# Shared expert of the last two batches and first two combines placed elsewhere in a fused attention and expert kernel

### What does this kernel compute?

```python
xn = _layernorm(x)                            # x: (8, 512, 256)
# attention: 16 heads, keys at distances 0, 1, 2, 4, ..., 256 only
s = (softmax(where(mask, q @ k.T * scale, -inf)) @ v) @ W_proj + b_proj
# experts
sh = gelu(xf @ sw1 + sb1) @ sw2 + sb2         # the shared expert, all tokens
topv, topi = top_k(xf @ gate_w.T + expert_bias, 2)
w = softmax(topv)
routed = sum over the two chosen e of w_e * (gelu(xf @ rw1[e] + rb1[e]) @ rw2[e] + rb2[e])
g = silu(sh + routed)
out = x + s * g
```

### What was edited?

The shared expert of batches 6 and 7 leaves stage b = 1 and is placed among the last batch's scores; its rows go straight into the buffers in which they are combined, with no store to DRAM and no load back. These buffers are those of the score products, so ScalarE waits for the fourth score sum of the last batch. Two read-back buffers change places, since the shared expert's weights live longer. One tile moves from stage b = 3 to stage b = 1. The two `comb` operations of batches 0 and 1 are done by GpSimd.

```diff
--- before.py
+++ after.py
@@ -65,6 +65,8 @@
 
 GS = 3
 OWN = 3
+
+FIRST = 2
 BANKS = 5
 YR = 8
 INV = 8
@@ -152,9 +154,11 @@
     return out
 
 
-TILES_AT = {1: 3, 2: 13, 3: 14, 4: 14, 5: 13, 6: 13}
+TILES_AT = {1: 4, 2: 13, 3: 13, 4: 14, 5: 13, 6: 13}
 INPUTS_AT = {3: 2, 4: 1, 5: 1, 6: 1, 7: 1, 8: 2}
-SHARED_AT = {1: (2, 3, 4, 5, 6, 7)}
+SHARED_AT = {1: (2, 3, 4, 5)}
+
+LATE = (6, 7)
 
 
 def shared(b):
@@ -169,7 +173,8 @@
         main[at:at] = stages
 
     b = B - 1
-    place(("sred", b, HALF), ("gload", 0), ("gload", 1))
+    place(("sred", b, HALF), ("gload", 0), ("gload", 1), *shared(LATE[0]))
+    place(("sred", b, WHOLE + 1), *shared(LATE[1]))
     place(("sred", b, WHOLE + 3), ("gload", 2), ("gsum", 0, 0), ("gsum", 0, 1))
     place(("sred", b, ND - 2), ("gload", 3), ("gsum", 1, 0), ("gsum", 1, 1), ("band",))
     place(("pv", b - 1, ND - 2), ("gload", 4), ("gload", 6), ("gsum", 2, 0), ("gsum", 2, 1))
@@ -379,7 +384,7 @@
 
 
 
-            y = [w1_f[:, 0:2 * TC], w1_f[:, 2 * TC:4 * TC], flat(ys[:]), flat(kslot[:, 0:2]), flat(kslot[:, 2:4])]
+            y = [w1_f[:, 0:2 * TC], flat(ys[:]), w1_f[:, 2 * TC:4 * TC], flat(kslot[:, 0:2]), flat(kslot[:, 2:4])]
             g = [w2_f[:, i * TC:(i + 1) * TC] for i in range(4)] + [xs_f[:, TC:2 * TC], flat(acc[1][:]), prod[0][:], prod[1][:]]
             return (y[b % GS if b < 2 * GS else b - GS].rearrange("p (t k c) -> p t k c", t=TT, k=2), g[b],
                     rows_f[:, C + b * TC:C + (b + 1) * TC])
@@ -423,6 +428,7 @@
         band_cleared, band_made, probs_made, probs_turned, last_made, turned, last_mixed = map(
             sem, ("band_cleared", "band_made", "probs_made", "probs_turned", "last_made", "turned", "last_mixed"))
         added, silu_made = sem("added"), sem("silu_made")
+        first_mixed, first_made = sem("first_mixed"), sem("first_made")
         sh_out = [sem("sh_out0"), sem("sh_out1")]
         xs_in = [sem(f"xs_in{i}") for i in range(XR)]
         y_out = [sem(f"y_out{i}") for i in range(YR)]
@@ -521,7 +527,7 @@
                         m = n - VS
                         sp.wait_ge(*sums(m // NSH, m % NSH + WHOLE))
                     shift(vslots[:, n % VS, :], vbuf[b % 2][:], DIST[i], v_in[n % VS])
-                if kind == "shdn":
+                if kind == "shdn" and a[0] not in LATE:
                     b, j = a
                     drained(sp, ("shdn", b, j))
                     sp.dma_start(shared_b[b, :, 2 * j:2 * j + 2, :], shb[j].rearrange("p (t c) -> p t c", c=C))\
@@ -537,22 +543,28 @@
                     if GS <= b < 2 * GS:
                         assert b - GS < OWN
                         drained(sp, ("gsum", b - GS, 0), ("gsum", b - GS, 1))
+                    if b == 2:
+
+                        drained(sp, ("shup", LATE[1], 0), ("shup", LATE[1], 1))
+                    if b == 3:
+                        drained(sp, ("shdn", LATE[1], 0), ("shdn", LATE[1], 1))
                     if b == 5:
                         drained(sp, ("mix", b, 0), ("mix", b, 1))
                     if b >= 2 * GS:
                         sp.wait_ge(sred_done, B * ND)
                     y, g, xo = comb(b)
                     sp.dma_start(y.rearrange("p t k c -> p (t k c)"), routed_b[b]).then_inc(g_in[b], 16)
-                    sp.dma_start(g, flat(shared_b[b])).then_inc(g_in[b], 16)
+                    if b not in LATE:
+                        sp.dma_start(g, flat(shared_b[b])).then_inc(g_in[b], 16)
                 if kind == "store":
                     b = a[0]
                     g = comb(b)[1].rearrange("p (t c) -> p t c", c=C)
                     if b < B - 1:
-                        sp.wait_ge(o_made, b + 1)
+                        sp.wait_ge(*((first_made, b + 1) if b < FIRST else (o_made, b - FIRST + 1)))
                         sp.dma_start(out_b[b], g).then_inc(o_out, 16)
                     else:
                         for j in range(2):
-                            sp.wait_ge(o_made, b + j + 1)
+                            sp.wait_ge(o_made, b - FIRST + j + 1)
                             sp.dma_start(out_b[b][:, 2 * j:2 * j + 2, :], g[:, 2 * j:2 * j + 2, :]).then_inc(o_out, 16)
             sp.wait_ge(o_out, 16 * (B + 1))
 
@@ -601,6 +613,14 @@
                     src = part[:, 0:TC - DIST[i] // P * C] if i < WHOLE else vslots[:, ring(i, b) % VS, :]
                     dst = flat(acc[b % 2][:])[:, lo // P * C:]
                     pool.tensor_tensor(dst, dst, src, ALU.add).then_inc(pv_added[b % 2], 1)
+                if kind == "comb" and a[0] < FIRST:
+                    b = a[0]
+                    y, g, xo = comb(b)
+                    drained(pool, ("gsum", b, 0), ("gsum", b, 1), ("proj", b, 0), ("proj", b, 1))
+                    pool.wait_ge(xo_in[b], 16)
+                    pool.tensor_tensor(g, g, xnt[:, b, :], ALU.mult).then_inc(first_mixed, 1)
+                    pool.wait_ge(first_mixed, b + 1)
+                    pool.tensor_tensor(g, g, xo, ALU.add).then_inc(first_made, 1)
                 if kind == "band":
                     drained(pool, ("tx", RT - 1))
                     pool.memset(band, 0.0).then_inc(band_cleared, 1)
@@ -655,6 +675,11 @@
                 if kind == "shdn":
                     b, j = a
                     src, free = full(act, stage)
+                    if b in LATE:
+
+                        act.wait_ge(sred_done, (B - 1) * ND + WHOLE)
+                        act.activation(comb(b)[1][:, j * T:(j + 1) * T], src[:], ACT.Copy).then_inc(free, 1)
+                        continue
                     if b:
                         act.wait_ge(sh_out[j], 16 * b)
                     act.activation(shb[j], src[:], ACT.Copy).then_inc(free, 1)
@@ -694,7 +719,7 @@
                     m = a[0]
                     src, free = full(act, stage)
                     if m < 2:
-                        act.wait_ge(sh_out[0], 16 * B)
+                        act.wait_ge(sh_out[0], 16 * (B - len(LATE)))
                     act.activation(hr_t[:, m % 2], src[:, 0:C], ACT.Copy).then_inc(free, 1)
                 if kind == "dn":
                     m = a[0]
@@ -702,7 +727,7 @@
                     if m >= YR:
                         act.wait_ge(y_out[m % YR], 16 * (m // YR))
                     elif m < 2:
-                        act.wait_ge(sh_out[1], 16 * B)
+                        act.wait_ge(sh_out[1], 16 * (B - len(LATE)))
                     act.activation(ys[:, m % YR], src[:, 0:C], ACT.Copy, scale=slot_w[:, m:m + 1]).then_inc(free, 1)
                 if kind == "gsum":
                     b, j = a
@@ -988,11 +1013,13 @@
                     b = a[0]
                     y, g, xo = comb(b)
                     rows_of = g.rearrange("p (t c) -> p t c", c=C)
-                    dve.wait_ge(g_in[b], 32)
+                    if b in LATE:
+                        drained(dve, ("shdn", b, 0), ("shdn", b, 1))
+                    dve.wait_ge(g_in[b], 16 if b in LATE else 32)
                     dve.tensor_tensor(y[:, :, 0, :], y[:, :, 0, :], y[:, :, 1, :], ALU.add).then_inc(added, 1)
                     dve.wait_ge(added, 2 * (b - OWN) + 1)
                     dve.tensor_tensor(rows_of, y[:, :, 0, :], rows_of, ALU.add).then_inc(added, 1)
-                if kind == "comb":
+                if kind == "comb" and a[0] >= FIRST:
                     b = a[0]
                     y, g, xo = comb(b)
                     if b < OWN:
@@ -1011,7 +1038,7 @@
                         continue
                     drained(dve, ("proj", b, 0), ("proj", b, 1))
                     dve.tensor_tensor(g, g, xnt[:, b, :], ALU.mult).then_inc(sg_done, 1)
-                    dve.wait_ge(sg_done, b + 1)
+                    dve.wait_ge(sg_done, b - FIRST + 1)
                     dve.tensor_tensor(g, g, xo, ALU.add).then_inc(o_made, 1)
 
         @block.tensor
```

### What does the profiler show before the change?

One profiled execution on the slowest core, in us unless ns is written; L12 is line 12 of the kernel. 1 busy time (PEld: TensorE's weight loads), 2 busy tenths in 40 slices (PEclk: granted clock), 3 DMA queues, 4 the chain that ended last, 5 costly groups with the idle time before them and its releaser, 6 DMA issues.

```text
span 511.6 us, 7374 instructions
## 1 busy us (share of the span) xinstructions
PE 438.1 (86%) x2246; PEld 359.2 (70%) x2246; DVE 440.5 (86%) x526; ACT 227.3 (44%) x544; POOL 276.5 (54%) x214
## 2 busy tenths in 40 slices
PE   1499997899898999999999997999999793819991
PEld 1488856785555788888888885888788672405981
DVE  5999569959981599989938996999799999999997
ACT  1146565734232555555646553555555342122131
POOL 2330004742341475888888888888887894344000
PEclk9999998999999999999999998999999997867996
DMA  8856715538245836982999299829983996699943
GB/s 298 300 214 193 211 41 184 167 97 233 82 145 185 226 96 174 262 221 79 260 269 244 90 251 250 234 85 246 267 227 86 273 263 189 223 299 365 359 154 136
DMA packets 44842, 104.59 MB, mean 204 GB/s; under 512 B 6849, under 2 KB 23490, under 8 KB 43782
## 3 DMA queue, kind: packets, MB, share of 16 engines
q1 hardware_dynamic: 38086, 86.56, 56.0%
q0 software_dynamic: 6720, 17.58, 12.4%
HBM read 35.95 MB, written 21.76 MB: 113 GB/s over the span
## 4 chain that ended last, share of the span: by engine, by line
PE 33%; POOL 23%; DVE 18%; issue 15%; DMA 6%; ACT 3%; SPq 1%; POOLq 0%; DVEq 0%
POOL acc L603 9%; PE bank_d L1041 8%; POOL routed L610 8%; PE bank_d L1032 7%; POOL xs L573 7%; PE bank_d L1102 5%; DMA w_e<-shared 3%; PE q_ps L1041 3%; DVE sco L897 2%; DMA xs<-normalised,reads 2%; PE bank_d L1037 1%; PE bank_d L1054 1%; DVE vslots L984 1%; DVE vslots L864 1%; DVE vslots L957 1%
## 5 line engine op out<-in xcount | busy, mean ns | idle before, releaser
L1032 PE MATMUL bank_d<-w_e,tile_f 128*128 x560 | 144.3, 380 | 0.1
L603 POOL TENSOR_TENSOR acc<-acc,vslots 128x1024 f32<-128x1024 f32 x42 | 100.1, 2383 | 54.2 <-DVE vslots L957 53.4
L1032 PEld LDWEIGHTS bank_d<-w_e,tile_f 128*128 128x128 f32 x560 | 96.6, 191 | 8.3 <-issue 0.3
L573 POOL DMA_INDIRECT xs<-normalised,reads x70 | 75.9, 1084 | 39.0 <-ACT tile_f L688 16.7
L610 POOL DMA_INDIRECT routed<-ys,writes x70 | 73.7, 1053 | 20.6 <-issue 19.8
L957 DVE TENSOR_TENSOR vslots<-vslots,prb_ps 128x1024 f32<-128x1024 f32 x42 | 50.6, 1211 | 21.3 <-DMA vslots<-v 21.3
L892 DVE TENSOR_TENSOR kslot<-q_ps,kslot 128x1024 f32<-128x1024 f32 x48 | 58.4, 1218 | 3.5 <-DMA kslot<-rows 3.5
L897 DVE TENSOR_REDUCE sco<-kslot 128x64 f32<-128x1024 f32 x48 | 57.4, 1211 | 0.0
L1030 PE MATMUL bank_d<-brow,tile_row 128*128 128x256 f32 x140 | 53.2, 380 | 1.5 <-ACT tile_f L688 1.0
L706 ACT ACTIVATE ys<-bank_d,slot_w 128x256 f32<-128x256 f32 x70 | 33.2, 474 | 39.7 <-PE bank_d L1032 39.7
L589 POOL TENSOR_TENSOR vslots<-vslots,cst 128x560 f32<-128x560 f32 x8 | 14.8, 1856 | 53.0 <-DVE vslots L864 53.0
(11 more groups left out here) (175 smaller groups left out, 862.1 us busy)
## 6 DMA issues: line engine op xcount, KB each, us to landing
kslot<-rows SPq DMA_DIRECT2D x24, 448.0 KB
vslots<-v SPq DMA_DIRECT2D x21, 448.0 KB
rows<-in_x SPq DMA_DIRECT2D x16, 512.0 KB, 9.0
normalised<-rows SPq DMA_DIRECT2D x8, 512.0 KB, 2.6
w_e<-routed SPq DMA_DIRECT2D x4, 1024.0 KB, 8.8
kslot<-rows SPq DMA_DIRECT2D x8, 504.0 KB
kslot<-rows SPq DMA_DIRECT2D x8, 480.0 KB
w_e<-in_w SPq DMA_DIRECT2D x2, 1792.0 KB, 10.7
```

The costliest lines, as they stand in the source:

```text
L573: pool.indirect_dma_start(xs[:, m % XR, :], None, xn_dram, bass.IndirectOffsetOnAxis(ap=reads[:, m:m + 1], axis=0), bounds_check=NT * P - ...
L603: pool.tensor_tensor(dst, dst, src, ALU.add).then_inc(pv_added[b % 2], 1)
L1032: mm = pe.matmul(o, left(c), right(c), start=False, stop=c == CH - 1)
```

### How fast was the old version?

| what | value |
| --- | --- |
| the profiled execution, its time and its span | 513.42 us, 511.6 us |
| TensorE matmul busy | 438.1 us (86%) |
| VectorE busy | 440.5 us (86%) |
| ScalarE busy | 227.3 us (44%) |
| GpSimd busy | 276.5 us (54%) |
| chain that ended last, by engine | PE 33%, POOL 23%, DVE 18%, issue 15%, DMA 6%, ACT 3% |
| a GpSimd add of 128x1024 (42 of them) | mean 2383 ns |
| 200 to 240 us: VectorE, GpSimd busy | 37.58, 34.23 us of 40 |
| 380 to 400 us: VectorE, GpSimd busy | 19.78, 16.74 us of 20 |
| 420 to 440 us: TensorE, VectorE, GpSimd busy | 9.90, 19.78, 7.59 us of 20 |
| 440 to 460 us: TensorE, VectorE, GpSimd busy | 10.02, 18.73, 9.78 us of 20 |
| 480 to 500 us: TensorE, VectorE, GpSimd busy | 18.73, 19.80, 0.00 us of 20 |

### Faster or slower?

Change in run time: -2.8%.

The changed kernel takes 499.91 us (median of 4 runs, 498.4 to 502.25); the kernel before, timed beside it, 514.41 us (513.72 to 516.05). The ratio is 0.9718, 95% interval 0.9673 to 0.9763, so 14.5 us less (12.2 to 16.8). The profiled execution of the changed kernel is its slowest, 502.25 us with a span of 500.5 us; spans fell by 11.1 us in the two profiles, and what the traces account for is to be measured against that.

A forecast was written before the change was run, and what follows sets the result against it. TensorE was taken to bound stage b = 1, VectorE and GpSimd together stages 2 to 6. 514 less 13 (stage b = 1), less 2 (moved tile), less 0 is 499 us; stated 499.5, range 496 to 504.

The forecast's parts named there:

- The deduction: Stage b = 1: about 4 us taken off 16.9 us, for the extra tile and one or two more tiles before the exponential.
- The ceiling of 14.1 us: Stage b = 1: VectorE's idle time for ScalarE's exponential, taken as the most it could gain; the estimate was 13 us.
- VectorE's 14.13 us of idle time: Stage b = 1: VectorE, done with its own work at 158.3 us, idles this long for ScalarE's exponential.
- The term of 2 us: Stage b = 3: the tile taken out relieves GpSimd of a gather and a scatter, some 2 us.
- the forecast sum of 15 us: Whole kernel: 13 us from stage b = 1, kept through stage 6, and some 2 us from the moved tile.
- The last scores: Last batch's scores: TensorE is half idle, so the added 16.9 us fit and the stage keeps its length.
- The first two combines: Last products: VectorE is spared 4.9 us, almost none gained, since the fourth product waits for TensorE's turned probabilities.
- the forecast idle time of 5.8 us: Last products: without the first two combines VectorE would wait some 5.8 us for TensorE's turned probabilities.
- the 9.5 us forecast: Last products: GpSimd needs four operations of about 2.38 us for the two combines, and is otherwise idle.
- the unlikely case: Last scores slide by 16.9 us and GpSimd's combines slow VectorE's by some 2 us: about 518 us; slower 0.04.

### Why was the prediction right?

Forecast were 499.5 us, 496 to 504, almost surely faster; measured were 499.91 us, from 514.41.

**The main cause.** Two shared-expert batches, 8.46 us of TensorE's time each, left a stage that TensorE bounds and that is followed by five more in which it is nearly full (busy 236.7 of 245.6 us). They went to the last batch's scores, where TensorE was busy 9.90 us of 20. Stage b = 1 became 12.3 us shorter: 60.66 us before, 48.34 us after, measured between VectorE's reductions of the exponentials of batches 0 and 1 (one for each batch, the softmax sum). The stages from there to batch 6 took as long as before, 245.6 and 245.0 us. TensorE's own account says the same. Up to batch 6's softmax sum, reached at 418.0 us before and at 406.1 us after, it was busy 378.6 us before and 364.9 us after. From there to the end it was busy 14.1 us more, and that part took 91.0 and 91.8 us. With this part of the change alone, the combines back on VectorE, the kernel took 500.53 us, 0.9692 of the time before (0.963 to 0.9754), as large a gain as that of the whole change (0.9718). The two batches also no longer pass through DRAM, which takes 2.1 MB off the DMAs (104.59 to 102.50 MB); no run separates that from TensorE's work.

**The size of that gain.** The prediction took 16.9 us for the two batches less some 4 us, for tiles that slip ahead of the exponential; 12.3 us was measured for 13. The deduction was right too. With the change ScalarE serves parts of three tiles before the exponential, where it served the first parts of one, and from TensorE's first tile to the exponential it is 8.75 us, not 4.18. The ceiling of 14.1 us was not one: with 3 tiles in the stage, as before, the stage became 14.5 us shorter (60.66 to 46.20 us). The idle time for the exponential leaves out the 3.16 us that VectorE had waited for a DMA just ahead of it, and that wait went too.

**Why the gain is kept.** The prediction capped the gain by VectorE's 14.13 us of idle time, and said that it is kept since VectorE and GpSimd set the pace in stages 2 to 6. The idle time is only the symptom. With the same work in stage b = 1, but the exponential and the query products placed ahead of the two shared batches, that idle time vanished just as well, and a wait of 17.73 us for the exponential stood at the end of the next stage in its place. The kernel took 513.94 us beside 516.01, a gain of 0.4% (ratio 0.9957, 0.9927 to 0.9987). From batch 0's softmax sum to batch 2's it took 107.2 us in that run, 107.1 before and 94.4 with the change. So it is TensorE's work that had to leave, and not the place of the exponential. The timelines fit this: TensorE's first tile began at 167.49 us before, at 151.60 us with the change and at 172.52 us in that run.

Which engine then bounds stages 2 to 6 is less clear than the prediction had it. In the kernel before, TensorE was busy 236.7 of these 245.6 us, VectorE 222.6 and GpSimd 201.9, so TensorE, which the prediction left out, was the fullest. But in these stages the chain that ended last ran to 47% through GpSimd's adds, gathers and scatters in the kernel before, and in the changed one to some 45% through TensorE's matmuls and 8% through GpSimd. The tiles pass through both, and no run tells the two apart. The sum does not depend on it.

**The moved tile.** The term of 2 us for a gather and a scatter fewer in stage b = 3 isn't borne out, and isn't excluded. With the tile put back the kernel took 501.87 us, 0.9735 of the time before (0.9687 to 0.9782); stage b = 1 was 2.1 us shorter, the stages to batch 6 together 1.3 us longer, and all from batch 0 to the end took 384.7 us, 385.1 with the change. A stretch of these stages differs by as much between traces of one and the same schedule. That a tile moved within a full chain only changes which stage pays for it fits the trace, and is not shown.

So the forecast sum of 15 us holds 2 us that no trace shows, and the nearness of 499.5 to 499.91 us is in part luck. Of the 14.5 us between the medians the two profiled executions show 11.2: that of the changed kernel was its slowest, 2.3 us above the median, and that of the kernel before lay 1.0 us below its own.

**The last scores.** Forecast: the added work fits and the stage keeps its length. It took 43.66 us before and 43.89 us after. Before, TensorE waited 9.91 us for a DMA ahead of the first sum of results read back from DRAM and 11.64 us ahead of the third. With the change ScalarE waited 7.08 us for the score buffer, the first of these sums came 10.4 us later and without a wait, and the third still waited for its DMA, 3.94 us.

**The first two combines.** Forecast: they give almost nothing, since VectorE's fourth value product of the last batch waits for TensorE's turned (shifted) probabilities. Right in the number, and half right in the reason. With the combines moved alone the kernel took 516.62 us beside 516.01, a ratio of 1.0013 (0.9983 to 1.0044). The wait for TensorE is there, but of the forecast idle time of 5.8 us only 0.64 us is: beside GpSimd's operations VectorE's three products ahead of it took 8.89 us and not 4.55, and ended almost level with TensorE. GpSimd's four operations took 12.4 us in the changed kernel, not the 9.5 us forecast, and in it they cost the third batch's combine 2.0 us, which the prediction had named for the unlikely case only. The wait for TensorE is not a firm one either: in the changed kernel it tied with VectorE's products, with the combines back on VectorE it was gone, and with the two combines left out altogether (the kernel then took 497.16 us) the fourth product started 8.8 us after the last softmax sum and not 11.25.

Whether this half of the change loses time is open. From the last softmax sum to the end it took 47.88, 48.02 and 48.19 us in three traces with the combines on GpSimd, and 46.30, 47.34 and 48.34 us in three with them on VectorE. The last two are of programs that are the same from batch 2 on, so one execution can differ from another by 1.0 us there; the ratios of whole runs show no difference.

### What carries over to other kernels?

When an engine idles for another one's small instruction, look at what stands ahead of that instruction in its engine's order, and whether that work or its place is the cost: reorder alone, and see whether the wait returns a stage later. Work moved out of a stage where its engine is full into one where it is half idle can shorten the kernel by nearly its own length, less what the schedule lets slip into the gap: here by 12.3 us of 16.9. Before work is handed from VectorE to GpSimd, find what VectorE would wait for next, and count how much the two slow each other while both run: here 4.9 us of work handed over, and 4.3 us lost in three products.

### What did the runs show of the hardware?

Three VectorE products of 1024, 768 and 512 columns with both inputs in SBUF took 4.55 us where GpSimd worked for the first 2 us only, 2.69 us where it did nothing, and 8.87 and 8.89 us beside GpSimd's two-input operations all the while. GpSimd's combines took 2.82 to 3.33 us in the changed kernel, against a mean of 2.38 for its adds. Products of the same kind whose second input is in PSUM took 2.34 us for two in either case. "SBUF — State Buffer" of the Trainium skill, in its section on who interferes with whom, says that a VectorE instruction with two SBUF inputs contends with a GpSimd instruction that reads SBUF. The traces agree, with 8.87 us against 2.69.

TensorE's granted clock was 0.74 and 0.81 in the two stretches of 20 us from 420 us of the kernel before, in which it was busy 9.90 and 10.02 us, and 1.00 in the two that answer to them with the shared batches there, busy 17.91 and 18.20 us. The third read-back sum's first pair of matmuls took 2.04 us after 11.64 us of waiting and also after 2.73 us (with the combines back on VectorE), 1.77 us after 3.94 us, and 1.10 us after 1.21 us. In the kernel before the granted clock was 0.50 for the 4 us that begin with that pair, and 1.00 from 467.7 us on, where the same pair took 1.02 us.

The same stage differed from one execution to the next by several microseconds: the stretch from batch 2 to 3 took 51.24 us with the change and 55.54 us in the run with the combines put back on VectorE, whose program is the same up to there. VectorE's waits for shifted values by DMA made most of it (2.80 and 4.58 us, against 5.89 and 5.05 us). One trace can't tell a gain of 2 us in such a stage.
